# Routing a mixture of experts on raw tokens, with scale and mean put in behind the router's products

### Which function is being tuned?

```python
x = x + _L1_xattn_ref(_layernorm(x), ctx, ctx, mask, ...)
x = x + _L1_ffn_ref(_layernorm(x), norm_scale, w_router, w_up, w_down)

def _L1_ffn_ref(x, norm_scale, w_router, w_up, w_down):
    skip = x
    s = norm_scale * rsqrt(mean(x * x, axis=-1) + 1e-6)
    xn = x * s
    scores = xn @ w_router.T                 # 8 experts
    scores_topk, idx = top_k(scores, 2)
    weights = softmax(scores_topk)
    ...                                      # per chosen expert e: u, gate = split(xn @ w_up[e].T)
    ...                                      # down = (u * silu(gate)) @ w_down[e].T, weighted and summed
    return out + skip
```

### Which lines change?

The router's products run on raw tokens. TensorE turns x_res directly, twelve tiles ahead of the last four out projections and four behind them. ScalarE copies them out without a scale; the norm's scale is multiplied into the router's weights at the kernel's start (wr_scaled). Both roots are taken from the variance of the first statistics in one activation. VectorE then multiplies the products by the joint root, and adds -mean times root times the column sums of the scaled weights, which TensorE gets from a product with ones. ScalarE, not VectorE, makes the 16 row tiles of xr and afterwards the 16 of x_res plus its normalised form. The experts' weights are loaded in three pieces: half of w_down when the third query block's scores are done, w_up and the other half behind the last product of attention; wdT moves to the space of the query ring. The store of the rows comes ahead of those to the output. The slot numbers are made ahead of the experts' numbers and the weights' parts.

```diff
@@ -149,6 +149,10 @@
         ln_std = sb("ln_std", [P, T])
         ln_rstd = sb("ln_rstd", [P, T])
         ends = sb("ends", [P, 2, T])
+        var2 = sb("var2", [P, 2, T])
+        rstd2 = sb("rstd2", [P, 2, T])
+        shift2 = sb("shift2", [P, 2, T])
+        wr_scaled = sb("wr_scaled", [P, DC, E])
         neg_max = sb("neg_max", [P, 1])
...
@@ -386,12 +390,25 @@
                         sp.dma_start(piece_i[:, 0:size], mask_t[:, ds(qb * TB + i, 1), first:first + size].rearrange("p a k -> p (a k)")
                                      ).then_inc(sem("piece_loaded"), 16)
 
+            def load_up():
+                sp.dma_start(wuT, a["w_up"]).then_inc(sem("up_loaded"), 16)
+
+            def load_down(half):
+                e = slice(E // 2 * half, E // 2 * half + E // 2)
+                sp.dma_start(wdT[:, e, :, :], a["w_down"][:, e]).then_inc(sem("down_loaded"), 16)
+
             def fast_attention(l):
                 for qb in range(2, QB):
                     sp.wait_ge(sem(f"scores_done{l}"), (qb - 1) * UNITS)
                     load_q(l, qb, qb % 2)
                     if l == 0:
                         look_at(*((0, 5) if qb == 2 else (5, T)))
+                if l:
+                    sp.wait_ge(sem("scores_done1"), (QB - 1) * UNITS)
+                    load_down(0)
+                    sp.wait_ge(sem("heads_done1"), QB * HG * KT)
+                    load_up()
+                    load_down(1)
 
             def attention(l):
                 for b in range(2):
...
@@ -444,18 +466,15 @@
                     fast_attention(l)
                 with sp.If(fast == 0):
                     attention(l)
-            sp.wait_ge(sem("tile_added1"), T + 1)
-            sp.dma_start(wuT, a["w_up"]).then_inc(sem("experts_loaded"), 16)
-            sp.dma_start(wdT, a["w_down"]).then_inc(sem("experts_loaded"), 16)
 
             def rows(t):
                 return t.rearrange("(t p) d -> p t d", p=P)
 
-            sp.wait_ge(sem("rows_made"), 1)
+            sp.wait_ge(sem("rows_made"), T)
+            sp.dma_start(rows(x_dram), xr).then_inc(sem("rows_stored"), 16)
+            sp.wait_ge(sem("rows_made"), 2 * T)
             sp.dma_start(rows(out[0:S]), x_res[:, :, :]).then_inc(sem("out_stored"), 16)
             sp.dma_start(out[S:S + P], x_res[:, 0, :]).then_inc(sem("out_stored"), 16)
-            sp.wait_ge(sem("rows_made"), 2)
-            sp.dma_start(rows(x_dram), xr).then_inc(sem("rows_stored"), 16)
             sp.wait_ge(sem("out_stored"), 32)
             sp.wait_ge(sem("y_added"), 16 * NT)
 
@@ -646,6 +665,16 @@
                         last = tr(ps[:, 6 + n % 2, (2 * c + k) * P:(2 * c + k + 1) * P], stage[:, n % 2, k, P * c:P * c + P], ident[:, :])
                 last.then_inc(sem("tokens_turned"), 1)
 
+            def turn_raw(n):
+
+                pe.wait_ge(sem("tile_added1"), 2 * n + 3)
+                if n >= 4:
+                    pe.wait_ge(sem("tokens_copied"), 3 * T // 2 + n - 1)
+                for c in range(DC):
+                    for k in range(2):
+                        last = tr(ps[:, n % 4, (2 * c + k) * P:(2 * c + k + 1) * P], x_res[:, 2 * n + k, P * c:P * c + P], ident[:, :])
+                last.then_inc(sem("tokens_turned"), 1)
+
             def judge(l):
 
                 pe.wait_ge(sem("bound_made"), l + 1)
@@ -724,8 +753,14 @@
                     if t >= HG * KT and t % KT == OUT_AT:
                         out_projection(t // KT - HG)
                 weighted(steps - 1)
+                if l:
+                    for n in range((T - TB) // 2):
+                        turn_raw(n)
                 for n in range(S // P - TB, S // P):
                     out_projection(n)
+                if l:
+                    for n in range((T - TB) // 2, T // 2):
+                        turn_raw(n)
 
             def attention(l):
 
...
@@ -809,11 +848,13 @@
                         last.then_inc(sem("ffn0_down"), 1)
 
             def moe():
-                turn_tokens("f1")
-                pe.wait_ge(sem("tokens_copied"), 4 * T // 2 + 2)
+                for c in range(DC):
+                    last = mm(ps[:, 4, 0:E], const("ones"), wr_scaled[:, c, :], start=c == 0, stop=c == DC - 1)
+                last.then_inc(sem("routed"), 1)
                 for t in range(T):
+                    pe.wait_ge(sem("tokens_copied"), 3 * T // 2 + t // 2 + 3)
                     for c in range(DC):
-                        last = mm(ps[:, 5, E * t:E * t + E], xnT[:, c, P * t:P * t + P], wrT[:, c, :], start=c == 0, stop=c == DC - 1)
+                        last = mm(ps[:, 5, E * t:E * t + E], xnT[:, c, P * t:P * t + P], wr_scaled[:, c, :], start=c == 0, stop=c == DC - 1)
                 last.then_inc(sem("routed"), 1)
 
                 pe.wait_ge(sem("counts_made"), 3)
@@ -825,8 +866,7 @@
                     for m in range(T // 2 * q, T // 2 * (q + 1)):
                         last = mm(ps[:, 7, 0:2 * NT], slot_hot[:, m, :], tile_value[:, m, :, :].rearrange("p i n -> p (i n)"), start=m == 0, stop=m == 2 * T - 1)
                 last.then_inc(sem("slots_summed"), 1)
-                pe.wait_ge(sem("experts_loaded"), 32)
-                pe.wait_ge(sem("placed"), 1)
+                pe.wait_ge(sem("up_loaded"), 16)
                 pe.wait_ge(sem("slots_known"), 1)
 
                 def expert(j):
@@ -892,6 +932,8 @@
 
                 turn_slots(0, 1)
                 weight_table()
+                pe.wait_ge(sem("placed"), 1)
+                pe.wait_ge(sem("down_loaded"), 32)
                 four(0)
                 with pe.Fori(1, NT // 4) as n:
                     four(n)
...
@@ -1033,11 +1075,7 @@
                         n = i * 2 + b
                         act.wait_ge(sem("tokens_turned"), n + n0 + 3)
                         src = ps[:, 6 + b, :].rearrange("p (c n) -> p c n", c=DC)
-                        if tag == "f1":
-                            nc.scalar.activation(xnT[:, 0, ds(n * 2 * P, 2 * P)], src[:, 0, :], ACT.Copy, scale=ns_col[:, 0:1]).then_inc(sem("act_scaled"), 1)
-                            nc.scalar.activation(xnT[:, 1, ds(n * 2 * P, 2 * P)], src[:, 1, :], ACT.Copy, scale=ns_col[:, 1:2]).then_inc(sem("tokens_copied"), 1)
-                        else:
-                            nc.scalar.copy(xnT[:, :, ds(n * 2 * P, 2 * P)], src).then_inc(sem("tokens_copied"), 1)
+                        nc.scalar.copy(xnT[:, :, ds(n * 2 * P, 2 * P)], src).then_inc(sem("tokens_copied"), 1)
 
             def fast_attention(l):
                 for n in range(QB * UNITS):
@@ -1103,11 +1141,29 @@
                     nc.scalar.activation(gate[:, r, :], gate[:, r, :], ACT.Copy, scale=qscale[:, 3, 0:1]).then_inc(sem("gated_quantised"), 1)
 
             def moe():
-                root("f1")
-                root("rms")
-                turn_tokens("f1")
+                for n in range(T // 2):
+                    act.wait_ge(sem("tokens_turned"), 3 * T // 2 + n + 3)
+                    nc.scalar.copy(xnT[:, :, 2 * P * n:2 * P * n + 2 * P], ps[:, n % 4, :].rearrange("p (c n) -> p c n", c=DC)).then_inc(sem("tokens_copied"), 1)
+                    if n == 5:
+                        nc.scalar.activation(ln_std[:, 0:1], const("ones")[:, 0:1], ACT.Sqrt).then_inc(sem("squared"), 1)
+                act.wait_ge(sem("var_done"), NORM["f1"] + 1)
+                nc.scalar.activation(var2[:, :, :], var2[:, :, :], ACT.Sqrt).then_inc(sem("std_done"), 1)
+
+                act.wait_ge(sem("var_done"), NORM["f1"] + 2)
+
+                def normal(i, to, t):
+                    nc.scalar.activation(to[:, t, :], x_res[:, t, :], ACT.Identity, scale=rstd2[:, i, t:t + 1],
+                                         bias=shift2[:, i, t:t + 1]).then_inc(sem("rows_made"), 1)
+
+                for t in range(T // 2 + 2):
+                    normal(1, xr, t)
                 act.wait_ge(sem("top2_found"), 1)
                 nc.scalar.activation(top1[:, 3, :], top1[:, 2, :], ACT.Exp).then_inc(sem("top2_exp"), 1)
+                for t in range(T // 2 + 2, T):
+                    normal(1, xr, t)
+                act.wait_ge(sem("rows_made"), T)
+                for t in range(T):
+                    normal(0, x_res, t)
 
                 def copy_slots(j, b):
 
...
@@ -1427,11 +1485,6 @@
 
             x_pair = region(ARENA - 2 * D, 2 * D).rearrange("p (k d) -> p k d", k=2)
 
-            def normalise_all(tag, to):
-                for t in range(T):
-                    v.tensor_scalar(to[:, t, :], x_res[:, t, :], ln_mean[:, t:t + 1], ln_rstd[:, t:t + 1], ALU.subtract, ALU.mult).then_inc(sem("normalised"), 1)
-                dve.wait_ge(sem("normalised"), T)
-
             def ffn0():
                 dve.sem_inc(sem("ffn0_done"), 4)
                 moments(x_res, LN_EPS, "f0")
@@ -1511,7 +1564,7 @@
                         v.tensor_tensor(x_res[:, t, :], x_res[:, t, :], ps[:, k % 4, 0:D], ALU.add).then_inc(sem("ffn0_done"), 1)
```

(73 more changed lines are left out.)

### What did one profiled run look like?

How to read it: one execution, slowest core, us unless ns; L and a number is a source line. 1 busy time by engine, 2 the same in 40 slices (tenths; PEclk the granted TensorE clock), 3 DMA queues, 4 the chain that set the end, 5 groups by cost and what they waited for, 6 DMA issues and landing times.

```text
span 1538.9 us, 29380 instructions
## 1 busy us (share of the span) xinstructions
PE 1306.9 (85%) x12342; PEld 591.8 (38%) x12343; DVE 649.8 (42%) x929; ACT 1026.5 (67%) x1255; POOL 143.3 (9%) x129
## 2 busy tenths in 40 slices
PE   7759999999998799421966999999999554999996
PEld 4423333333332344311832333333333242666664
DVE  4454644444344444779363313323233475222221
ACT  4549999999997233775047999999999421222221
POOL 1130000000000000000022000000000001444442
PEclk9879999999999799655987999999999756999998
DMA  7673131131120000101224000010000290222222
GB/s 268 223 247 108 56 115 57 49 119 44 55 66 12 1 1 0 45 0 63 74 82 172 2 20 26 2 44 2 2 2 2 84 359 18 42 41 47 45 44 31
DMA packets 45668, 102.72 MB, mean 67 GB/s; under 512 B 3705, under 2 KB 27897, under 8 KB 44346
## 3 DMA queue, kind: packets, MB, share of 16 engines
q1 hardware_dynamic: 37608, 89.60, 16.7%
q0 software_dynamic: 7648, 10.55, 4.3%
q10 hardware_dynamic: 290, 0.79, 0.1%
HBM read 66.58 MB, written 34.66 MB: 66 GB/s over the span
## 4 chain that ended last, share of the span: by engine, by line
PE 81%; DVE 8%; ACT 6%; DMA 2%; issue 1%; POOL 1%; DVEq 0%; POOLq 0%; SPq 0%; ACTq 0%
PE ps L682 25%; PE ps L695 23%; PE ps L854 9%; PE ps L790 6%; PE ps L871 4%; PE ps L808 3%; PE ps L568 2%; PE ps L709 2%; PE ps L611 1%; DMA arena<-stack_q 1%; PE ps L863 1%; PE ps L637 1%; DVE amax L1494 1%; DVE arena L1493 1%; PE ps L816 1%
## 5 line engine op out<-in xcount | busy, mean ns | idle before, releaser
L1048 ACT ACTIVATE streams<-ps 128x1024 f32<-128x1024 f32 x832 | 765.6, 1263 | 8.7 <-PE ps L682 8.1
L682 PE MATMUL ps<-arena 99*32 99x512 bf16 x6656 | 465.4, 383 | 13.2 <-DMA arena<-stack_q 13.0
L695 PE MATMUL ps<-streams,arena 128*32 128x512 f32 x3328 | 431.1, 594 | 1.0 <-ACT streams L1048 1.0
L682 PEld LDWEIGHTS ps<-arena 99*32 99x32 bf16 x6656 | 152.9, 96 | 420.5 <-ACT streams L1048 219.5
L854 PE MATMUL ps<-arena,streams 128*128 x312 | 141.6, 597 | 1.7 <-ACT streams L1116 1.7
L1341 DVE COPY streams<-ps 128x512 f32<-128x512 f32 x32 | 22.1, 692 | 274.9 <-PE ps L695 274.9
L695 PEld LDWEIGHTS ps<-streams,arena 128*32 128x32 f32 x3328 | 100.8, 111 | 88.3 <-ACT streams L1048 2.8
L1344 DVE RECIPROCAL streams<-streams 128x512 f32<-128x512 f32 x32 | 107.3, 3353 | 1.1
L1632 DVE TENSOR_TENSOR streams<-ps,streams 128x512 f32<-128x512 f32 x39 | 27.0, 692 | 175.5 <-ACT streams L1132 99.8
L1132 ACT ACTIVATE streams<-ps 128x512 f32<-128x512 f32 x39 | 23.3, 597 | 115.1 <-PE ps L854 115.1
L790 PE MATMUL ps<-streams 128*128 128x512 f32 x192 | 85.8, 608 | 3.0 <-ACT streams L1067 3.0
(11 more groups left out here) (239 smaller groups left out, 1188.8 us busy)
## 6 DMA issues: line engine op xcount, KB each, us to landing
arena<-stack_q SPq DMA_DIRECT2D x8, 1584.0 KB
arena<-stack_k SPq DMA_DIRECT2D x8, 1287.0 KB
stage<-in_mask_Bx1xSxS_if SPq DMA_DIRECT2D x16, 400.5 KB, 3.2
stage<-in_mask_Bx1xSxS_if SPq DMA_DIRECT2D x16, 400.0 KB, 3.1
stack_q<-w_ffn SPq DMA_DIRECT2D x8, 768.0 KB, 4.2
stack_q<-w_ffn SPq DMA_DIRECT2D x8, 512.0 KB, 4.9
arena<-in_w_down SPq DMA_DIRECT2D x1, 4096.0 KB, 32.4
stack_k<-w_ffn SPq DMA_DIRECT2D x4, 624.0 KB, 3.2
```

Source lines behind the costliest of these rows:

```text
L682: last = mm(ps[32 * c:32 * c + 32, 2 * b + i, :], k_stack[0:STACK + NPART, blk, h, at:at + 32], q_ring[0:STACK + NPART, qb % 2, h, :], sta ...
L695: last = mm(ps[32 * i:32 * i + 32, 6 + g % 2, :], v_aug[:, k, g // 2 * 4 + i, g % 2 * DK:g % 2 * DK + 32], ring[:, (2 * t + i // 2) % RING ...
L1048: nc.scalar.activation(ring[:, n % RING, :], ps[:, 2 * (n % 3):2 * (n % 3) + 2, :].rearrange("p b n -> p (b n)"), ACT.Exp, scale=DK ** -0. ...
```

### How long did it take before?

| what | value |
|---|---|
| time, median of 3 runs | 1540.79 us (1540.34 to 1541.67) |
| the profiled execution: its time, its span | 1540.94 us, 1538.9 us |
| busy share of TensorE, ScalarE, VectorE | 85%, 67%, 42% |
| granted TensorE clock, mean of the span | 0.912 |
| last product of attention on TensorE ends | 1209.8 us |
| experts' weights: issued, time to landing (up; down) | 1223.14 us, 23.2 us; 1223.87 us, 32.4 us |
| store of the rows to x_rows: issued, time to landing | 1257.16 us, 10.3 us |
| ScalarE, one 128x256 activation (L1037, L1126) | 474 ns, 473 ns |
| expert loop, one tile of 128 slots at full clock (chain of waits, 1311.81 to 1317.63) | 5.82 us |

### Did it help?

Run time went down by 0.99%.

The changed kernel takes 1525.7 us (median of 4 runs, 1525.51 to 1526.56) against 1541.2 us of the kernel before on the same chip: a ratio of 0.9901, 95% interval 0.9883 to 0.9918.

The account below looks back on a forecast made before the run. The prediction took a chain of small steps to set the time where the change acts. Terms -25 + 0.6 gave about -24.5 us, with 1 us put on the clock: 1515.3 us, range 1508.5 to 1519.

Parts of the forecast that it names:

- Main cause of the gain: Between attention's last addition and the router's scores: normalisations, root waits and paced turning leave the chain, 25 us less.
- the path behind the last addition: From last addition to scores: two turns of about 1.1 us, mean's product about 0.4, router 12.1; about 14.5 us, not 39.4.
- The load is off the path: Experts' weights, before the expert loop: their load starts about 13 us earlier and is off the path.
- The clock: Last projections and router: 3 to 8 us more gain if turns keep it at 1.00; 1 us put on it.
- The reordering of the slot numbers: Behind the router: slot numbers 2.0 us earlier, less about 1 us waiting for TensorE; weight table gains nothing, may lose 0.3.
- The strongest counter-case: Expert loop, about 240 us: without the pause, granted 0.1 less clock, costing the gain and more, 1545 us; slower: 0.02.

### Why was the prediction right in its direction and wrong in its size?

**Main cause of the gain: right.** The forecast said that the second normalisation, the waits for roots and the paced turning would leave the path between the last addition to the tokens and the scores. That path went from 39.4 to 22.6 us, 16.8 us less, and the kernel from 1541.2 to 1525.7 us. The rest of the way, from the end of the slots' one-hot rows to the first steady expert tile and to the end of the kernel, hardly moved.

**Main cause of the miss: TensorE's jump over the unused slow attention branch, taken while the experts' weights were loading.** The forecast gave the path behind the last addition 14.5 us and counted nothing between the last turn and the products behind it; the program has no wait there. TensorE stood still for 7.2 us at that place. The step that failed is this term of the sum: the way from the last turn to those products, put at nothing. The parts, forecast and measured:

| part behind the last addition | forecast | measured | without the slow branch |
|---|---|---|---|
| turns | about 2 | 0.7 | 0.7 |
| pause | 0 | 7.2 | 0 |
| product with ones | 0.4 | 1.0 | 0.35 |
| router's products | 12.1 | 13.7 | 9.5 |
| sum | 14.5 | 22.6 | 10.6 |

The gain fell 10.0 us short of the forecast: 8.1 us are this path, 1.0 us is the gain by the clock that was added and did not come, and some 1 us is spread over the rest (attention ended 0.55 us later, the expert loop took 0.5 us more). With nothing for TensorE to jump over the kernel took 1512.0 us; with the router's products ahead of the jump, where the jump falls into a wait for VectorE, 1513.5 us. In the kernel before, the same jump lay in the 18.6 us for which TensorE waited for the first staged tokens, so no row of it showed a price:

```profile
1241.18 1.11 PE L637 MATMUL ps<-consts,stage 128*128 128x128 f32 x4 [18.57 <-DVE stage L1622]
```

The forecast took that idle time for a wait for VectorE alone.

**"The load is off the path": wrong.** TensorE's expert products never wait for the weights, but their early issue lengthened the pause. With the bulk issued only after the jump the pause was 3.0 us and the kernel took 1517.1 us; with the bulk issued at the last tile, as before the change, 3.1 us and 1518.5 us; issued at the last product of attention, 7.2 us and 1525.7 us. Moving the load earlier, on its own, costs some 7 us here and gives nothing.

The Trainium skill, in "Runtime: NRT & Kernel Launch", section "Instruction fetch mechanics", says that an engine's prefetch of its code is purely sequential, and that a taken branch to a page outside its window must first fetch that page by DMA. The trace agrees as far as it goes: the pause is there with the slow branch in between (7.2 us) and gone without it. The DMA queues show when code was moved. In each of the three kernels with a pause it ends 1.2 to 1.5 us after a code packet of 16 KB (one of the profile's kind "instruction") has landed (us, from the trace's DMA records):

| kernel | last turn ends | this packet | next product starts |
|---|---|---|---|
| changed kernel | 1224.38 | 1229.04 to 1230.13 | 1231.57 |
| load issued behind the jump | 1222.05 | 1222.42 to 1223.51 | 1225.04 |
| load issued at the last tile | 1224.63 | 1225.16 to 1226.58 | 1227.74 |

```profile
q8 instruction: 1, 0.02, 6.8%
q8 instruction: 1, 0.02, 6.8%
q8 instruction: 1, 0.02, 8.9%
```

These are the queue's lines for the microsecond in which each packet starts (1229:1230, 1222:1223, 1225:1226; packets, MB, share of 16 engines' time). The packet takes 1.1, 1.1 and 1.4 us, so it is not itself slow in the changed kernel: it starts late, 4.7 us after the last turn where it was 0.4 and 0.5. A wait behind weights issued up to 14 us earlier would fit this, and also the load at the last tile, which kept the DMA engines as busy during the pause (342 GB/s, against 365 GB/s in the changed kernel) but had only just begun. This is argued and not shown: the trace does not say which engine a code packet serves, another one of 16 KB starts at 1224.38 in the changed kernel, and without the slow branch one starts at 1225.05 and nothing waits. What is shown by runs is that the jump and the early load together make the long pause.

**The clock: named as the open term; its condition was not met.** The forecast allowed 3 to 8 us of gain if the turns ahead of the last projections kept the clock up, and put 1 us on it. They did not: those turns ran at 0.97, then came 3.7 us of waiting for VectorE, and the projections took 6.38 us at 0.55, as before (6.35 at 0.59). But the clock rose to 1.00 towards their end. Where the products followed at once they took 9.5 us, where a pause of 3 us stood between them 12.5, behind 7.2 us 13.7, all of the last at 0.50 (1.2 GHz, where 1.00 is 2.4). The starts of the 64 products in the traces show that it is the clock: they follow each other every 112 ns at 1.00 and every 213 ns at 0.50, and 42, then 12 or 13, then none of them ran at the short distance. In the kernel before, 18 of them did. For 0.50 throughout the forecast charged 1 us over the 12.1 us of before; the price was 1.6 us, with 0.6 more in the product with ones. So the pause cost its own 7.2 us, 4.2 in the router's products and 0.7 in the product with ones: 12 of the 13.7 us by which leaving out the slow branch made the kernel faster.

**The reordering of the slot numbers: right.** The forecast let them come 2.0 us earlier behind the slots' one-hot rows, less about 1 us of waiting for TensorE, and gave the weight table no gain. Their first operation now starts 0.8 us behind the one-hot rows, 0.7 of it that wait, where it was 2.0. What the table starts on has changed: before, it followed the turn of the first gathered tokens; now it waits for its operands from VectorE, which come 0.9 us later behind the one-hot rows. From the end of these rows to the end of the table it was 11.6 us before (1283.38 to 1294.95) and is 12.0 us now (1267.50 to 1279.47), about as forecast ("may lose 0.3").

**The strongest counter-case did not come.** A granted clock lower by 0.1 in the expert loop was feared. It was 1.00 from 1310 to 1400 us in both kernels, and from the first steady tile to the end the loop took 229.5 us before (1309.42 to 1538.9) and 230.0 us after (1293.44 to 1523.4).

### What carries over to other kernels?

When work moves forward into an engine's idle time, ask what else that time hid: TensorE's jump over a long branch left no row while the engine waited anyway, and came due when the wait was gone. Put the critical instructions ahead of the jump, in both branches, so that it falls where the engine must wait for another; this alone took 1525.7 us to 1513.5. Do not start a bulk load long ahead of such a jump when nothing needs it yet: judge a load by what it delays, not only by who waits for it.

### What did the runs show of the hardware?

- The jump over the long branch on TensorE cost 3.0 us with the DMA engines quiet (8 GB/s), 3.1 us with a bulk load issued 0.7 us ahead of it (342 GB/s during the pause), and 7.2 us with the load issued 14 us ahead of it (365 GB/s). Without the branch the early load cost nothing at this place.
- The other engines jumped over slow branches of their own without such a pause. In the changed kernel VectorE's first operation behind its jump started at 1224.16 us, 0.03 us after its last statistics and 0.5 us after its last addition, just before TensorE's pause began (1224.38) and under the same load. ScalarE's first instruction behind its jump, a table load, started at 1209.20 us, 0.02 us after its last exponential ended, and ahead of the bulk load's issue at 1210.36. So not every jump costs this. For each of four groups of heads TensorE's slow branch spells out 33 products and turns, VectorE's 8 operations; ScalarE's has 2 operations in all. Whether the length of what is jumped over decides was not tried.
- The clock can be at 1.00 while TensorE idles: it averaged 0.85 over 6 us of the long pause, and was 0.50 once TensorE had work again. 64 records of products with 8 columns took 9.5 us when started at once, 13.7 us behind the pause.
- The clock averaged 0.55 over the 7 us with the last projections, which followed 3.7 us of idleness, and was at 1.00 right behind them.
